# Other places for the steps of attention and routing within a period of two row tiles

### Which function is being tuned?

```python
# 1: retention, 16 heads of 64
n = layernorm(x)
q, k, v = n per head @ wq, wk, wv
ret = ((q @ k.T) * D) @ v              # D[s,t] = gamma**(s-t) for s >= t, else 0
norm = (ret - mean) / sqrt(var + 1e-5) # within each head
gate = n @ w1
x = x + (silu(gate) + norm * gn_scale + gn_bias) @ w2
# 2: mixture of 8 experts, 2 chosen per row, and a shared expert
n = layernorm(x)
probs = softmax(n @ router_w); topw, topi = top_k(probs, 2)
routed = sum over the chosen e of topw * (silu(n @ w1[e]) @ w2[e])
shared = sigmoid(n @ gate_w) * ((silu(gate_s) * up_s) @ down)   # gate_s, up_s = halves of n @ gate_up
x = x + routed + shared
```

### What does the change do?

Only the numbers of the table `AT` change. No instruction, tile, buffer or wait is added or taken away; the steps of a period, and with them the banks, come in another order. Turn goes from 0.1 to 0.283 of a period and the first three broadcasts behind it move closer together; the second norm and its transposes (`st2`, `ln2`, `tr2`) come later; the down products go from 0.7, 0.8, 0.9 and 1.0 to 0.682, 0.86, 0.89 and 0.988; the next group's first norm (`ln1`, `tr1`) comes later; the routing is spread differently, with its last two scatters at 1.6; and the converting transfers (`c`) begin up to 0.7 of a period earlier.

```diff
 AT = {
-    "t0": (-0.04, 0.04, 0.25, 0.0, 0.08, 0.6),
-    "t1": [(i + 0.5) / 24 for i in range(24)],
-    "t2": (0.1, 0.3, 0.37, 0.44, 0.51, 0.58, 0.63, 0.69, 0.68, 0.76, 0.74, 0.79, 0.84, 0.87, 0.93, 0.97, 1.05),
-    "b": (0.12, 0.27, 0.42, 0.57, 0.7, 0.8, 0.9, 1.0),
-    "r": (0.08, 0.14, 0.2, 0.36, 0.45, 0.3, 0.55, 0.65, 0.8, 1.1, 1.15, 1.2, 1.25),
-    "c": [(i + 0.5) / 8 for i in range(8)],
+    "t0": (-0.05, 0.162, 0.315, 0.029, 0.166, 0.756),
+    "t1": (0.019, 0.04, 0.041, 0.129, 0.173, 0.177, 0.282, 0.297, 0.357, 0.372, 0.378, 0.447, 0.471, 0.505, 0.597,
+           0.612, 0.622, 0.665, 0.72, 0.721, 0.828, 0.872, 0.959, 0.991),
+    "t2": (0.283, 0.332, 0.339, 0.363, 0.502, 0.625, 0.653, 0.698, 0.662, 0.804, 0.739, 0.863, 0.933, 0.939, 0.989,
+           1.04, 1.051),
+    "b": (0.214, 0.315, 0.345, 0.505, 0.682, 0.86, 0.89, 0.988),
+    "r": (0.052, 0.199, 0.287, 0.431, 0.556, 0.335, 0.601, 0.79, 0.834, 0.87, 1.032, 1.585, 1.614),
+    "c": (-0.63, -0.234, -0.156, 0.049, 0.301, 0.472, 0.473, 0.771),
 }
```

### Where does the old version spend its time?

One profiled execution on the slowest core, in us unless ns is written; L12 is line 12 of the kernel. 1 busy time (PEld: TensorE's weight loads), 2 busy tenths in 40 slices (PEclk: granted clock), 3 DMA queues, 4 the chain that ended last, 5 costly groups with the idle time before them and its releaser, 6 DMA issues.

```text
span 761.9 us, 15999 instructions; the slowest of 8 cores (749.4 to 761.9 us)
## 1 busy us (share of the span) xinstructions
PE 672.0 (88%) x5736; PEld 450.5 (59%) x5736; DVE 345.4 (45%) x904; ACT 279.8 (37%) x482; POOL 238.4 (31%) x225
## 2 busy tenths in 40 slices
PE   2378889899899798999997896999999999995995
PEld 2255566575675565756655473757666575754472
DVE  3446657678587577683876753201001022313200
ACT  3354442641634335515331210333433333431342
POOL 1233132422603523324013133342524334340304
PEclk9997899999999999999999997999999999999998
DMA  8999999999999999999817297979999999999528
GB/s 193 222 214 160 172 157 112 134 157 128 125 142 118 137 151 125 148 104 153 102 57 192 111 198 221 292 110 290 173 285 223 280 235 262 251 234 265 83 52 129
DMA packets 48677, 131.35 MB, mean 172 GB/s; under 512 B 6976, under 2 KB 7360, under 8 KB 48592
## 3 DMA queue, kind: packets, MB, share of 16 engines
q0 software_dynamic: 27984, 64.02, 60.5%
q1 hardware_dynamic: 20176, 65.14, 29.9%
q10 hardware_dynamic: 432, 1.08, 0.5%
HBM read 132.96 MB, written 58.11 MB: 251 GB/s over the span
## 4 chain that ended last, share of the span: by engine, by line
PE 44%; DMA 22%; DVE 13%; issue 11%; ACT 3%; POOL 2%; SPq 2%; DVEq 1%; another core or an unknown queue 1%; POOLq 0%; ACTq 0%
DMA stage<-wl 14%; PE P L711 9%; PE P L727 9%; PE P L675 8%; DMA xr<-x 5%; PE P L631 4%; PE P L516 3%; DMA out<-xr 3%; PE P L687 2%; POOL rstd L1216 2%; DVE u L857 2%; DVE pb L827 2%; DVE stt L777 2%; DVE gate L860 2%; ACT x L1111 1%
## 5 line engine op out<-in xcount | busy, mean ns | idle before, releaser
L711 PE MATMUL P<-xst,ew 128*128 128x288 bf16 x1024 | 136.5, 290 | 9.4 <-DVE xst L1014 9.1
L675 PE MATMUL P<-x2T,wgu_sb 128*128 128x256 bf16 x1024 | 121.4, 277 | 4.0 <-issue 3.5
L711 PEld LDWEIGHTS P<-xst,ew 128*128 128x128 bf16 x1024 | 98.9, 99 | 38.1 <-issue 13.3
L675 PEld LDWEIGHTS P<-x2T,wgu_sb 128*128 128x128 bf16 x1024 | 100.2, 99 | 20.4 <-issue 6.5
L727 PE MATMUL P<-ew,hT 128*128 128x512 bf16 x512 | 111.8, 379 | 0.0
L1014 DVE COPY xst<-P 128x1024 bf16<-128x1024 bf16 (+1 forms) x40 | 25.5, 637 | 154.4 <-PE P L698 150.2
L1216 POOL TENSOR_TENSOR rstd<-gtmp,mhalf 128x16 bf16<-128x16 f32 x16 | 46.7, 2918 | 155.3 <-DVE gtmp L838 155.3
L1147 ACT ACTIVATE hT<-P 128x288 bf16<-128x288 f32 x128 | 51.2, 412 | 106.1 <-PE P L711 99.3
L1261 POOL DMA_INDIRECT out<-yb,meta x32 | 51.1, 1596 | 113.1 <-ACT yb L1158 113.1
L727 PEld LDWEIGHTS P<-ew,hT 128*128 128x128 bf16 x512 | 49.9, 98 | 59.0
L1158 ACT ACTIVATE yb<-P,meta 128x512 f32<-128x512 f32 x64 | 44.0, 687 | 69.2 <-PE P L727 67.4
(11 more groups left out here) (136 smaller groups left out, 849.7 us busy)
## 6 DMA issues: line engine op xcount, KB each, us to landing
wbd<-we POOLq DMA_DIRECT2D x48, 512.0 KB, 51.6
ew<-wbd SPq DMA_DIRECT2D x12, 2048.0 KB, 20.5
stage<-wl SPq DMA_DIRECT2D x16, 1024.0 KB
xr<-x SPq DMA_DIRECT2D x16, 512.0 KB, 17.4
out<-xr SPq DMA_DIRECT2D x16, 512.0 KB, 16.2
wgu_sb<-wgu POOLq DMA_DIRECT2D x1, 4096.0 KB, 59.7
x2rd<-x SPq DMA_DIRECT2D x16, 256.0 KB
w1a_sb<-w1a POOLq DMA_DIRECT2D x1, 2048.0 KB, 29.1
```

Of the source, the lines that this page charges most:

```text
L675: mm = e.matmul(bank[:, GT * j:GT * j + GT], wgu[:, 2048 * k + col:2048 * k + col + 128], x2T[g % 2][:, GT * k:GT * k + GT], start=(k == 0 ...
L711: mm = e.matmul(bank[:, 0:HC], ew[e_ % 3][:, 1024 * k + 128 * f_:1024 * k + 128 * f_ + 128], xst[e_ % 2][:, CAP * k + HC * c:CAP * k + HC ...
```

### How long did it take before?

| what | before |
|---|---|
| time, median of 3 runs | 767.65 us (766.37 to 770.01) |
| profiled execution | 763.49 us, span of the slowest core 761.9 us |
| spans of the 8 cores | 749.4 to 761.9 us |
| TensorE matmul busy | 672.0 us (88%) |
| VectorE busy | 345.4 us (45%) |
| ScalarE busy | 279.8 us (37%) |
| GpSimd busy | 238.4 us (31%) |
| TensorE's share of the chain that ended last | 44% |
| transfers' share of that chain | 22% |

### Did it help?

The edit saved 2.7% of the run time.

The change made the kernel faster: 749.74 us, median of 5 runs, against 768.81 us for the kernel before in the same comparison; ratio 0.9728, 95% interval 0.9671 to 0.9784.

The account below looks back on a forecast made before the run. TensorE was taken to set the pace, so only its waits could be gained: 9 + 2.5 + 1 - 5 = 7.5 us, from 767.65 to about 760 us, with 751 to 769 in 8 of 10.

Parts of the forecast that it names:

- TensorE sets the pace in the attention: Steady attention periods: TensorE busy 37.0 of 40 us, so only what makes it wait can be gained.
- what follows shifts whole: After the attention: everything moves earlier as a whole, so 767.65 us becomes about 760.
- 9 us of the wait for the power go: Factors' transposes behind GpSimd's 2.9 us power: of 10.1 us in six waits, 9 us go.
- 1 us of the output products' waits for the gates: Output products behind the gates: of 6.8 us, partly in the untouched order after the attention, 1 us goes.
- 2.5 us of the second norm's wait: Second norm's transposes waiting for ScalarE: of 4.8 us in seven waits, about 2.5 us go.
- 5 us for VectorE loaded at once: Bunched broadcasts and pairs of value and score products load VectorE: 5 us of new waits, half a microsecond or so a period.
- The rival: x loads behind stores of old rows come too late for the norm: 2 to 3 us in seven periods; slower 0.17.

### Why was the prediction wrong in size and range?

**Main cause.** The factors' transposes stood at the start of a period (the time from one group's first query product to the next group's), where TensorE had only a down product, two query products and the router's to do while GpSimd's power took its 2.9 us, and so waited for it, 1.6 to 1.9 us in a steady period. Behind that wait stood a second one, hidden by it: ScalarE made the next group's first norm ahead of the copies that TensorE needed next. The new order takes both away, and a steady period in which nothing comes late falls from 49.9 to 47.9 us (the median of the cores over seven periods from 328.1 to 312.6 us). With these transposes (turn) and the broadcasts behind them alone moved in the old order, the wait for the power was gone, but from the second steady period on one in which nothing came late still took 50.1 us, and the kernel took 0.9892 times the time before. With the next group's first norm moved as well, the steady period was 47.9 us and the kernel took 0.984 times the time before, in two executions. With turn and the broadcasts put back into the new order, it took 1.0165 times the time before (interval 0.9991 to 1.034), where the whole change takes 0.9728, and its steady period was 54.7 to 55.5 us; that is not the price of the wait for the power alone, which was 1.5 us of the 7 a period, beside 2.0 at the output products, which the new order makes when these steps are put back, and 3.3 of the clock. Some 5.8 of these 15.5 us lie in the first two periods: on core 7, in the second, the wait for the power fell from 3.1 to 1.0 us and that of the output products for the gates from 2.9 to 1.0.

**Right: TensorE sets the pace in the attention, and what follows shifts whole.** TensorE's share of the chain that ended last rose from 44% to 60%. From the first query product of the last group to the last down product the cores took 109.8 to 116.3 us before and 111.6 to 115.3 after.

**Right, a little small: 9 us of the wait for the power go.** From the start to 420 us that wait was 13.3 us in seven times on the core profiled before, and 1.0 us in one on the slowest core after. The forecast read it from 60 us on and so missed the first, of 3.1 us at 57 us.

**Too small: 1 us of the output products' waits for the gates.** The forecast left most of their 6.8 us to the order after the attention. They fell to 3.8 us on the cores profiled; over the eight cores they were 5.6 to 8.4 before and 1.0 to 3.9 after.

**Right in size, but given back: 2.5 us of the second norm's wait.** It fell from 4.8 to 2.6 us. The router's products behind it, however, went from 0.7 us to 9.5, since they now follow the transposes with only query products between. With the whole second stage moved (turn, broadcasts, output products, second norm, router) and nothing else, the ratio was 0.9967 (0.9918 to 1.0016).

**Wrong: 5 us for VectorE loaded at once.** This is the term that failed. The three broadcasts close together and the pairs of value and score products held TensorE up for 1.0 us in all after the change, from 60 to 420 us, where the score products had waited 1.9 us for the same before: a gain of 0.9 and not a cost of 5. New waits did come, but for ScalarE, and the sum had no term for them: 8.8 us more at the router's products and 3.2 at the sums of squares for the head norm (0.3 to 3.5). In a steady period these two, 0.97 and 0.5 us, are all that is left, about what the small waits that went had taken. Without the 5 us the sum would have been a gain of 12.5 us, and TensorE's gaps in the seven periods fell by 13.0; since the sum lacks these 12 us and had other gains too small, that they come so close is luck.

**Not in the sum: waits that stand behind one another.** With turn and the broadcasts alone moved, the wait for the power went and the old order's steady period stayed at 50.1 us, because the transposes of the next group's first norm then waited 1.3 us for ScalarE. The sum took one wait for one gain; that held only because the rest of the change happened to move the second wait's cause as well.

**Not in the sum: the clock.** With turn and the broadcasts put back into the new order, TensorE's granted clock fell to 1.2 GHz twice in each period, right behind an idle stretch of 2.0 us and behind one of 2.5 us in two pieces; the mean of 0.94 over the period's 55 us cost 3.3 us a period, as much as the waits themselves. The Trainium skill (TensorE: Matmul & The Clock Gate, "What's actually happening") has it that activity releases the throttle and that idleness brings it back; the trace agrees in kind. In the kernel before it fell so in the first two steady periods on every core, 1.7 us each time on most; after the change in the first of them on five cores, in the next three on none, and in the last again on five. Over the five steady periods the median core lost 4.3 us to it before and 3.4 after, so it is no large part of this gain.

**The rival was real, but too small.** The strongest way to the other side was that the x loads come late behind the stores of old rows. (Its 2 to 3 us in each of seven periods make 774 to 781 us; the 774 forecast is the lower end.) They do come late, in one period: in the last of the seven the kernel after the change takes 52.7 us by the median of the cores and up to 57.0, where the two cores on which they are late by no more than 1.3 us take 47.9. The transfers stand one behind the other by the order in which SyncE issues them: the load waits for a store, and the next store stands behind the load, so 20.26, 18.96 and 23.67 us follow one another. The 16 DMA engines were busy all the while (a share of 1.03 to 1.05 from 200 to 320 us), so why each took that long stays open as well. With the converting transfers put back the delay came in the period before (55.0 us) and did not go. The kernel before has it too, mostly in one period, 1.0 to 3.4 us on four of the cores; that it grows with the shorter periods is argued, as no run took the order of the stores and loads apart. Nor is all of the loss its own: on three of the six cores that lose time there, TensorE stopped for 2.6 to 5.6 us inside a block of products with nothing named that it waited for. So some 5 us of the gain were given back, by both.

**Left open.** The slowest core gained 21.4 us, the median core 18.7. On the slowest cores 13.2 of that lie in the seven periods. Some 4.4 are that the slowest core of the profiled execution before went from the last down product to the first expert product in 8.6 us, where the median took some 4.7 and the slowest core after 4.2, so that this part is not seen to come of the change; the rest was not followed up. With turn and the first norm alone moved, the steady period is that of the whole change and the kernel still takes 0.984 of the time before and not 0.973: the other 8 us or so come with the rest of the order, or are scatter of two executions; in the trace its last three of the seven periods were longer, with late loads and such stops. Nor was it tried which of the other moved steps (retention, down products, routing) makes the first norm's place indifferent in the new order.

### What carries over to other kernels?

When a list of steps runs several stages at once, look at what each engine does in the few microseconds after a short, slow step on another engine (here a 2.9 us power), and put work that needs nothing of it in between; but read the next engine's queue at that place too, since a wait can hide another of nearly its size. Price a wait of TensorE with what its clock does behind it, not with its length alone. And before you charge a bunching of small steps, look how large the waits of that kind are in the trace (here 1.9 us in 360, where 5 more were charged), and look at the steps that the new order sets close behind a copy on another engine.

### What did the runs show of the hardware?

ScalarE's order counts in the copies that others wait for: two norm passes of 1.24 us ahead of copies of 0.56 us cost TensorE 1.3 us a period. The Trainium skill (Perfetto Trace Analysis, "Tensor Engine Instruction") says that ScalarE and VectorE keep strictly to their order, unlike TensorE's weight loads; the trace agrees, with `xn` at 194.17, `qt` at 195.31, `xn` at 195.99 and `qt` at 197.12 us, though ScalarE had stood idle for 1.94 us before the first and the product that the first `qt` copies was done by 192.2 us.

Not expected was that, with turn and the broadcasts put back into the new order, waits of 2.0 and of 1.0 and 1.5 us, in a period of 55 us in which TensorE's only other gap was one of 0.5 us, were followed by 1.2 GHz every time on that core; waits of 0.97 and 0.5 us in the kernel after the change were not (1.00 in three windows of 48 us).

Nor were the stops inside a block of products. After the change they took 3.5, 5.6 and 2.6 us on cores 0, 1 and 7 in the last period. Each time a transfer of the queue that the profile calls "instruction" was under way (at 285.8, 288.1 and 320.9 us, 0.9 to 1.4 us long); that TensorE waited for its next instructions is likely by this, but not shown.
